# A two-layer decoder on eight cores: early identity, inputs over two queues, cross maxima over two banks, and last steps by 128 tokens

### What is the reference?

```python
x = x + _L0_attn_ref(_layernorm(x), ...)            # window of 32, 16 heads of 8, rope, RMS-normed q and k
x = x + _L0_xattn_ref(_layernorm(x), ctx_1024, ...) # cross attention to 77 context tokens
x = x + _L0_ffn_ref(_layernorm(x), ...)             # gelu, 512 wide
x = x + _L1_attn_ref(_layernorm(x), ...)            # linear attention, causal, gate, layernorm
x = x + _L1_xattn_ref(_layernorm(x), ctx_1024, ctx_1024, mask, ...)
x = x + _L1_ffn_ref(_layernorm(x), ...)

def _L1_ffn_ref(x, ...):
    base = x @ W_base + b_base
    h = relu(einsum('btd,ndh->nbth', x, W_enc) + b_enc)
    recon = einsum('nbth,nhd->nbtd', h, W_dec) + b_dec
    losses = mean((recon - x)**2, axis=(2, 3))      # one number for each expert and batch row
    adp = connected_idx[argmin(losses, axis=0)]
    mid = relu(x @ W_down[adp] + b_down[adp])
    return base + mid @ W_up[adp] + b_up[adp]
```

### What does the change do?

Half 1 of `X` and pack_a from its cos table on are issued from ScalarE's queue, ahead of its first table load; the identity is a transfer of its own behind half 0 of `X`, and packs c, d and e are issued once the first half's keys are done. The filling products at the start are 8 and 3 instead of 10 and 4, and elsewhere they are added, taken out or moved; in all there are 80 instead of 72. `cross_maxima` reduces two banks in one instruction. In the last block half 1's transposes, copies, encoder products and Relus are done in two steps of 128 tokens, in other banks, and each of the two Gram banks is signalled by itself.

```diff
-        bank = [[ctx.enter_context(nc.psum_tensor(f"bank{b}{i}", [P, 512], F32)) for i in range(4)]
-                for b in range(NB)]
+        banks = [ctx.enter_context(nc.psum_tensor(f"banks{b}", [P, 4, 512], F32)) for b in range(NB)]
+        bank = [[banks[b][:, i, :] for i in range(4)] for b in range(NB)]
...
-            for b in HALVES:
-                sp.dma_start(X[b][:, :, :], d["x"][T * b:T * (b + 1)].rearrange("(c p) e -> p c e", p=P)).then_inc(x_in[b], 16)
-            sp.dma_start(packs["a"][0][:, 0:first], d["pack_a"][:, 0:first]).then_inc(pack_in["a"], 16)
-            sp.dma_start(packs["a"][0][:, first:], d["pack_a"][:, first:]).then_inc(tables_in, 16)
+            sp.dma_start(X[0][:, :, :], d["x"][0:T].rearrange("(c p) e -> p c e", p=P)).then_inc(x_in[0], 16)
+            sp.dma_start(packs["a"][0][:, 0:P], d["pack_a"][:, 0:P]).then_inc(ident_in, 16)
+            sp.dma_start(packs["a"][0][:, P:first], d["pack_a"][:, P:first]).then_inc(pack_in["a"], 16)
...
+            sp.wait_ge(k_done[0], 1)
             for key in ("c", "d", "e"):
...
+            def second_inputs():
+                first = columns(PACK_A)[0]["cos"][0]
+                act.dma_start(X[1][:, :, :], d["x"][T:2 * T].rearrange("(c p) e -> p c e", p=P)).then_inc(x_in[1], 16)
+                act.dma_start(packs["a"][0][:, first:], d["pack_a"][:, first:]).then_inc(tables_in, 16)
...
+            def copy_last(c):
+                act.wait_ge(xnT_ps[1], LN_F1 + 1 + c)
+                act.activation(xnT[1][:, WIN + P * c:WIN + P * (c + 1)], bank[1][LAST_XNT[c]][:, tok(c)], ACT.Copy,
+                               accum_out=x_sum[:, 1 + c:2 + c]).then_inc(xnT_done[1], 1)
...
             def encode(b):
-                act.wait_ge(enc_ps[b], 1)
                 for c in range(NC):
+                    act.wait_ge(enc_ps[b], c + 1 if b else 1)
...
             def cross_maxima(b, l, c):
...
-                for g in range(NG):
-                    dve.wait_ge(xa_ps[b], (NG * NC + 1) * l + NG * c + g + 1)
-                    dve.tensor_reduce(shift[b][:, c, g, 0:GH], bank[b][g][:, 0:GK].rearrange("p (h k) -> p h k", k=S2),
-                                      AX.X, ALU.max).then_inc(xa_max[b], 1)
+                for g in (0, 2):
+                    dve.wait_ge(xa_ps[b], (NG * NC + 1) * l + NG * c + g + 2)
+                    dve.tensor_reduce(shift[b][:, c, g:g + 2, 0:GH],
+                                      banks[b][:, g:g + 2, 0:GK].rearrange("p g (h k) -> p g h k", k=S2),
+                                      AX.X, ALU.max).then_inc(xa_max[b], 2)
...
             def start_warm():
-                pe.wait_ge(zeros_set, 1)
-                keep_warm(bank[0][0], WARM_START)
-                pe.wait_ge(x_in[0], 16)
-                keep_warm(bank[0][0], 4)
-                pe.wait_ge(pack_in["a"], 16)
+                pe.wait_ge(constants_set, ZEROS_SET)
+                keep_warm(bank[0][0], WARM_START)
+                pe.wait_ge(ident_in, 16)
...
+            def transpose_last(c):
+                pe.wait_ge(xn_done[1], NC * LN_F1 + c + 1)
+                pe.transpose(bank[1][LAST_XNT[c]][:, tok(c)], norm_target(1, LN_F1, c), ident).then_inc(xnT_ps[1], 1)
...
+            def last_encoder(c):
+                pe.wait_ge(xnT_done[1], X_LN[LN_F1] + c)
+                pe.matmul(halves(bank[1][LAST_ENC[c]])[:, c, :], xnT[1][:, WIN + P * c:WIN + P * (c + 1)], w("e", "w_enc"),
+                          start=False, stop=True, skip_group_check=True).then_inc(enc_ps[1], 1)
...
             start_warm()
+            keep_warm(bank[0][0], 3)
             transpose_xn(0, LN_ATT0)
-            keep_warm(bank[0][1], 1)
+            keep_warm(bank[0][1], 2)
             transpose_xn(1, LN_ATT0)
...
-            keep_warm(bank[1][0], 5)
+            keep_warm(bank[1][0], 3)
             transpose_shift(0, 0)
+            keep_warm(bank[0][1], 6)
             transpose_xn(1, LN_X0)
...
             encoder_bias(0)
+            keep_warm(bank[0][0], 1)
             cross_output(1, 1)
-            keep_warm(bank[0][0], 1)
+            keep_warm(bank[0][0], 2)
             transpose_xn(0, LN_F1)
-            keep_warm(bank[0][2], 2)
-            encoder_bias(1)
-            encoders(0)
-            transpose_xn(1, LN_F1)
+            last_bias(0)
+            last_bias(1)
+            encoders()
+            transpose_last(0)
+            transpose_last(1)
             gram(0)
-            encoders(1)
+            last_encoder(0)
+            last_encoder(1)
             gram(1)
             own_down()
```

More of the change, by code:

```diff
@@ L61 @@
 MASKED = -1e30
-WARM_START = 10
+WARM_START = 8
 def part(r):
@@ L206, in decoder_kernel @@
         loss_gram = sb("loss_gram", [P, 2])
-        x_sum = sbs("x_sum", [P, 1])
+        x_sum = sb("x_sum", [P, 1 + NC])
+        x_total = sb("x_total", [P, 1])
         loss_bias = sb("loss_bias", [P, NE])
@@ L220, in decoder_kernel @@
         mid_s = sb("mid_s", [P, NPE, P])
-        x_in, stored = sems("x_in"), sem("stored")
+        x_in, stored, ident_in = sems("x_in"), sem("stored"), sem("ident_in")
         pack_in = {key: sem(f"pack_{key}_in") for key in packs}
@@ L226, in decoder_kernel @@
         SMALL = 16 * 7
-        eps_set, ones_set, zeros_set = sem("eps_set"), sem("ones_set"), sem("zeros_set")
-        pad_zero = sem("pad_zero")
+        constants_set = sem("constants_set")
+        ZEROS_SET, EPS_SET, PADS_SET, ONES_SET = 1, 4, 6, 8
         v_room, x_one, shift_set, stack_set = (sems(n) for n in ("v_room", "x_one", "shift_set", "stack_set"))
@@ L284, in decoder_kernel @@
         NOW = slice(WIN, WIN + T)
+        GRAM_BANK = (1, 0)
+        LAST_XNT, LAST_ENC = (0, 3), (2, 1)
         def tok(c):
@@ L333, in _ @@
         def _(pool):
-            pool.memset(zeros[:, :], 0.0).then_inc(zeros_set, 1)
+            pool.memset(zeros[:, :], 0.0).then_inc(constants_set, 1)
             for i, value in enumerate((1e-5, 1e-6, 4e-5)):
[L336 to L340, removed]
+                pool.memset(eps[:, i:i + 1], value).then_inc(constants_set, 1)
+            pool.memset(xnT_row[:, 0:WIN], 0.0).then_inc(constants_set, 1)
+            pool.memset(kT_row[:, 0:WIN], 0.0).then_inc(constants_set, 1)
+            pool.memset(ones[:, :], 1.0).then_inc(constants_set, 1)
+            pool.memset(ones_b[:, :], 1.0).then_inc(constants_set, 1)
             for b in HALVES:
@@ L399, in own_features @@
             def own_features(b):
-                pool.wait_ge(xnT_done[b], X_LN[LN_F1])
+                pool.wait_ge(xnT_done[b], X_LN[LN_F1] + b)
                 pool.tensor_tensor(ownT_parts[b][:, :, :], xnT[b][:, NOW].rearrange("p (c t) -> p c t", c=NC),
@@ L438, in rsqrt_ln @@
                 if (b, ln) == (0, LN_ATT0):
-                    act.wait_ge(eps_set, 3)
+                    act.wait_ge(constants_set, EPS_SET)
                 act.wait_ge(stats_done[b], 2 * NC * (ln + 1))
@@ L450, in copy_xnT @@
                 if ln == LN_F1:
-                    act.activation(xnT[b][:, NOW], bank[b][0][:, 0:T], ACT.Copy, accum_out=x_sum[b][:, 0:1]
+                    act.activation(xnT[b][:, NOW], bank[b][0][:, 0:T], ACT.Copy, accum_out=x_sum[:, 0:1]
                                    ).then_inc(xnT_done[b], 1)
@@ L580, in encode @@
             def encode(b):
-                act.wait_ge(enc_ps[b], 1)
                 for c in range(NC):
+                    act.wait_ge(enc_ps[b], c + 1 if b else 1)
                     act.activation(hx[b][:, c, :].rearrange("p (n x) -> p n x", n=2)[:, :, 0:P],
-                                   halves(bank[b][1])[:, c, :].rearrange("p (n h) -> p n h", n=2), ACT.Relu
+                                   halves(bank[b][LAST_ENC[c] if b else 2])[:, c, :].rearrange("p (n h) -> p n h", n=2), ACT.Relu
                                    ).then_inc(enc_done[b], 1)
@@ L590, in middle @@
                 for j in range(NPE):
-                    act.activation(mid[:, j, :], bank[1][2][:, tok(j)], ACT.Relu, bias=w("e", "b_down")[:, j:j + 1]
+                    act.activation(mid[:, j, :], bank[1][3][:, tok(j)], ACT.Relu, bias=w("e", "b_down")[:, j:j + 1]
                                    ).then_inc(mid_done, 1)
@@ L599, in pick_middle @@
                                    ).then_inc(mid_picked_act, 1)
+            second_inputs()
             log_exp_tables()
@@ L722, in _ @@
             square_x(1)
-            copy_xnT(1, LN_F1)
+            copy_last(0)
+            copy_last(1)
             encode(1)
@@ L964, in loss_terms @@
                 for b in HALVES:
-                    dve.wait_ge(xnT_done[b], X_LN[LN_F1])
+                    dve.wait_ge(xnT_done[b], X_LN[LN_F1] + b)
                     dve.wait_ge(xsq_done[b], 1)
-                dve.tensor_tensor(x_sum[0][:, :], x_sum[0][:, :], x_sum[1][:, :], ALU.add).then_inc(loss_step, 1)
+                dve.tensor_reduce(x_total[:, :], x_sum[:, :], AX.X, ALU.add).then_inc(loss_step, 1)
                 dve.wait_ge(loss_step, 1)
```

(71 more changed lines are left out.)

### Where does the old version spend its time?

One profiled execution on the slowest core, in us unless ns is written; L12 is line 12 of the kernel. 1 busy time (PEld: TensorE's weight loads), 2 busy tenths in 40 slices (PEclk: granted clock), 3 DMA queues, 4 the chain that ended last, 5 costly groups with the idle time before them and its releaser, 6 DMA issues.

```text
span 143.0 us, 3354 instructions; the slowest of 8 cores (141.6 to 143.0 us)
## 1 busy us (share of the span) xinstructions
PE 129.4 (90%) x1352; PEld 88.1 (62%) x1352; DVE 88.8 (62%) x261; ACT 78.7 (55%) x181; POOL 20.8 (15%) x55
## 2 busy tenths in 40 slices
PE   6999999989877999999889788998996999999890
PEld 2266766947654665679668555785664755456760
DVE  0608999393896875645875776846796961644240
ACT  3235438359615968896939684021814979723150
POOL 8300000002004200202000364000102000134500
PEclk9999999999999999999999999999999999999999
DMA  3999692000000000000000000000000000000000
GB/s 68 200 310 322 208 342 102 5 0 5 2 0 0 5 0 0 5 0 0 0 0 0 5 2 5 0 5 5 0 0 0 0 0 5 0 2 2 0 0 23
DMA packets 2340, 5.81 MB, mean 41 GB/s; under 512 B 507, under 2 KB 1300, under 8 KB 2068
## 3 DMA queue, kind: packets, MB, share of 16 engines
q1 hardware_dynamic: 2324, 5.59, 12.7%
HBM read 5.52 MB, written 0.07 MB: 39 GB/s over the span
## 4 chain that ended last, share of the span: by engine, by line
PE 76%; DVE 13%; ACT 5%; issue 2%; POOL 0%; DVEq 0%; ACTq 0%; POOLq 0%
PE bank L1168 12%; PE bank L1151 9%; PE bank L1340 5%; PE bank L1361 4%; PE bank L1349 4%; PE bank L1163 3%; DVE shift L879 3%; PE bank L1318 3%; PE bank L1172 3%; PE bank L1452 3%; PE bank L1514 3%; PE bank L1231 3%; PE bank L1246 2%; DVE win_probs L928 2%; PE bank L1431 2%
## 5 line engine op out<-in xcount | busy, mean ns | idle before, releaser
L1151 PE MATMUL bank<-zeros 128*128 128x512 bf16 x72 | 22.9, 428 | 1.3 <-POOL zeros L334 1.3
L360 POOL TENSOR_TENSOR X<-X,rows 128x256 f32<-128x256 f32 x6 | 4.4, 726 | 75.3 <-DVE xn L755 75.3
L441 ACT ACTIVATE lnv<-mv,eps 128x2 f32<-128x2 f32 x14 | 4.1, 296 | 20.1 <-DVE mv L750 20.0
L879 DVE TENSOR_REDUCE shift<-bank 128x4 f32<-128x308 f32 x32 | 12.9, 470 | 1.0 <-PE bank L1318 0.9
L1151 PEld LDWEIGHTS bank<-zeros 128*128 128x128 bf16 x72 | 7.4, 112 | 7.9 <-issue 3.7
L1340 PE MATMUL bank<-q_stack,k_stack 100*103 100x256 f32 (+1 forms) x48 | 10.0, 313 | 0.0
L870 DVE SCALAR_TENSOR_TENSOR q_stack<-bank,pack_b,q_stack 32x256 fp32r<-32x256 f32 x16 | 7.1, 477 | 4.5 <-ACT q_stack L512 4.4
L760 DVE TENSOR_TENSOR X<-X,bank 128x256 f32<-128x256 f32 x10 | 4.2, 420 | 8.2 <-PE bank L1172 7.0
L1168 PE MATMUL bank<-xnT_row,pack_b 128*128 128x256 f32 x32 | 7.9, 388 | 1.2 <-ACT xnT_row L454 0.9
L1340 PEld LDWEIGHTS bank<-q_stack,k_stack 100*103 100x103 f32 (+1 forms) x48 | 6.5, 169 | 3.5 <-ACT probs L525 1.5
L525 ACT ACTIVATE probs<-bank,mask_col 103x512 f32<-103x512 f32 (+1 forms) x12 | 7.8, 683 | 1.4 <-PE bank L1340 1.3
(11 more groups left out here) (206 smaller groups left out, 274.9 us busy)
## 6 DMA issues: line engine op xcount, KB each, us to landing
pack_b<-in_pack_b SPq DMA_DIRECT2D x1, 1272.5 KB, 11.3
pack_e<-in_pack_e SPq DMA_DIRECT2D x1, 1038.5 KB, 14.4
pack_a<-in_pack_a SPq DMA_DIRECT2D x1, 709.5 KB, 7.8
pack_c<-in_pack_c SPq DMA_DIRECT2D x1, 514.0 KB, 11.1
pack_d<-in_pack_d SPq DMA_DIRECT2D x1, 481.0 KB, 12.4
pack_a<-in_pack_a SPq DMA_DIRECT2D x1, 400.0 KB, 5.6
pack_m<-in_pack_m SPq DMA_DIRECT2D x1, 328.0 KB, 8.6
X<-in_x SPq DMA_DIRECT2D x2, 128.0 KB, 3.2
```

The lines of the kernel that those rows point to most:

```text
L879: dve.tensor_reduce(shift[b][:, c, g, 0:GH], bank[b][g][:, 0:GK].rearrange("p (h k) -> p h k", k=S2), AX.X, ALU.max).then_inc(xa_max[b], 1)
L1151: pe.matmul(target[:, :], zeros[:, 0:P], zeros[:, :], start=True, stop=True)
```

### How long did it take before?

| | before |
|---|---|
| time, median of 3 | 145.25 us (145.25 to 145.44) |
| the profiled execution's own time | 144.75 us |
| its span on the slowest core | 143.0 us (cores 141.6 to 143.0) |
| TensorE products, busy | 129.4 us, 90% of the span |
| VectorE, busy | 88.8 us, 62% |
| ScalarE, busy | 78.7 us, 55% |
| GpSimd, busy | 20.8 us, 15% |
| chain that ended last | TensorE 76%, VectorE 13%, ScalarE 5% |
| filling products (line 1151) | 72, mean 428 ns, 9.1% of the chain |
| granted TensorE clock | 0.997 to 1.000 on the eight cores |

### What was predicted before the run?

TensorE was taken to hold 76% of the chain of waits, so most of an earlier start should reach the end. The terms 0.9 + 0.2 + 0.5 - 0.4 gave 1.2 us saved: 144.05 us, range 142.9 to 145.5.

### Did it help?

Slower: a run takes 2.1% more time than it did.

The change made the kernel slower: 148.44 us, median of 6 runs (147.42 to 149.24), against 145.34 us for the kernel before in the same series; the ratio is 1.021, 95% interval 1.016 to 1.026.

What follows compares the result with a forecast made beforehand.

Steps and rivals of the forecast that it cites:

- lands at about 7.4 as it does now: At the start: the rest of pack_a still lands at about 7.4 us, so the first projection starts 0.9 us earlier.
- strongest way to the other side: At the start: tables on ScalarE's queue delay the rest of pack_a a microsecond; 147.1 us at worst; slower overall had 0.19.
- The early identity: At the start: with the identity loaded by itself, filling products end near 6.1 us; two transposes then take about 0.9 us.
- The fillers inside the kernel: Behind the start: 11 more filling products at 0.24 us each, most falling into waits; charged 0.4 us.
- The maxima: Cross maxima: two reductions of two banks save roughly 0.2 us a set; only some sets end a wait, 0.2 us in all.
- The last block: At the end: by 128 tokens, the first block's Relu runs under the second encoder product, saving 0.5 us.
- The earlier start of VectorE on the gram: At the end: it brings nothing, since own_down and own_base stand before the losses on TensorE.

### Why was the prediction wrong?

The prediction was 144.05 us, faster by 1.2 us, with a range of 142.9 to 145.5 us; the kernel took 148.44 us.

**The main cause.** The change puts pack_a from its cos table on (the tables, 709.5 KB) on ScalarE's queue, issued at 1.26 us, and leaves the weights of the first projections (336 KB) on SyncE's queue, issued at 1.73 us behind half 0 of X and the identity. Both queues move over the same time, and the tables land first, near 7.9 us, the weights near 10.3 us on the slowest core; before, the weights landed at 7.3 us. So the first projection starts at 10.49 us on the mean of the cores and not at 8.47. With the loads and the fillers at the start alone changed, the kernel was slower by 2.7%; with these put back and all else kept, it was 0.6% faster than before; with only the tables moved back behind the weights on SyncE's queue and all else of the change kept, 1.0% faster (143.76 us). The last one shows that it is the tables on a queue of their own, and neither the splitting of pack_a nor the second queue as such. The Trainium skill, on the page "DMA: Bandwidth & Descriptors", section "Queues, rings and completion order", says that each DMA engine takes turns between the queue rows that have work, packet by packet. The landing times agree with that: the larger transfer, alone on its queue after 128 KB, overtook the smaller one that stood behind others; the turns themselves are not seen in these runs.

**The step that failed: that the rest of pack_a "lands at about 7.4 as it does now".** The prediction let the first projection start 0.9 us earlier, on the condition that the rest of pack_a lands when it did before. It lands 3 us later on the slowest core, and the term was -2.0 us and not +0.9. The condition could have been doubted: the tables had stood behind the weights in one queue, and the DMA engines were already moving 310 to 342 GB/s in three of the slices of the load. The prediction's own strongest way to the other side named this rival, and put the weights only one microsecond late.

The early identity, the first half of the same term, was missed too. The transposes were to start near 6.1 us; on the eight cores they started at 5.99 to 9.54 us, 7.48 on the mean, no earlier than before (7.47), as the identity's 64 KB landed as late as 8.2 us. The first two, put at about 0.9 us, took 0.38 to 0.64. With only the tables moved back, the transposes started at 5.85 us on the mean and the first projection at 7.92: that is 0.55 us earlier than before, and not 0.9, although the condition on the weights was then nearly met (they landed at 7.4 to 8.2 us). On six of the eight cores the second half's transposes, which stand ahead of the projection in TensorE's order, still waited 0.30 to 0.87 us for VectorE.

**The step that was missing: the clock.** No term of the prediction had a price for a wait of TensorE. On the slowest core TensorE stood idle 2.61 us for the weights, and then the granted clock was 0.50 (1.2 GHz) from 10 to 16 us: the first eight projections took 3.78 us and not 1.97. From the first projection to the end this core needed 136.6 us, where three cores whose first eight took 1.99 us needed 133.6. That is 3.0 us, and the metric takes the slowest core. It is the price in the profiled run: four of the other cores lost 0.8 to 1.7 us, and in half of the six runs the slowest core's mean clock was 0.988 or more; what held those cores back, no trace shows. The Trainium skill's page "TensorE: Matmul & The Clock Gate", section "HAM oscillation — how this bites in real kernels", describes the same chain in a loop, a wait for a DMA after which the engine goes on at half clock; the trace agrees on three of the eight cores, with 0.50. The fewer fillers at the start, 11 for 14, are not the cause by themselves: with the tables moved back and the same 11 fillers, the granted clock was 0.997 to 1.000 and the first eight projections took 1.90 to 1.99 us on every core.

**The fillers inside the kernel: right in kind, half in size.** The prediction charged 0.4 us for 11 more fillers behind the start, most of them in waits. On cores at the upper level the new placing costs 0.9 us: with the old fillers put back, the part from the first projection to the end fell from 133.6 to 132.7 us. Four of them stand ahead of the linear attention's products, whose wait before was only 0.36 us for VectorE, and cost about 0.4 us there. By the timed ratios of the two kernels (0.994 and 0.990) the price is 0.4%, 0.6 us, with intervals that overlap.

**The maxima: right in sum.** 0.2 us were forecast, from 0.2 us a set. A set of four reductions fell from 1.64 us to 1.50 us with two, 0.14 us. On core 3 the second cross attention's maxima of half 0 began 2.39 us later than before and ended 2.13 us later, so 0.26 us came back there, part of it from the fillers beside them. Without the new loads and fillers, everything up to the first gram gained 0.24 us on the core compared.

**The last block: right.** 0.5 us were forecast from the Relu of one block running under the other's encoder product. The gap before the second gram fell from 0.57 to 0.14 us, 0.43 us. The earlier start of VectorE on the gram brought nothing more: on core 3 the first gram to the end moved from 2.14 to 1.72 us behind, all of it in that gap. Maxima and last block together, without the new loads and fillers: 133.4 us became 132.7. The kernel was then 1.0% faster, 1.4 us, twice what these cores show; where the other 0.7 us come from stays open.

**The sum, by the slowest core of each profile.** The first projection came 2.0 us later, the low clock cost 3.0 us, all else changed cost 0.2 us, and the profiled core of before had waited 1.1 us longer for its last store than the other seven did: 2.0 + 3.0 + 0.2 - 1.1 = 4.1 us, against 146.9 - 143.0 = 3.9 us of span.

### What carries over to other kernels?

Here the order on one queue worked as a priority: with the tables behind the weights they landed after them (10.0 against 7.3 us before), and on a second queue they landed ahead of them (7.9 against 10.3). So a large transfer that is needed late is better kept in the same queue, behind the small one that TensorE waits for. When loads are moved, write the bytes that must land ahead of each consumer, before and after; an early first piece is worth nothing if the next one it needs comes later. A wait near the start costs its own length and, on some cores, time at the lower clock behind it. The length of the wait did not tell which: after 1.99, 2.61 and 2.76 us of idle TensorE three cores fell to 0.50, after 1.91 us one did not, and with the loads alone changed one did not after 2.33 us. The slowest core was not the one with the longest wait.

### What was not expected of the hardware?

The same small transfer landed at very different times on the eight cores. The identity, 64 KB, issued at 1.23 us in the changed kernel, took 3.5 us on core 5 and 7.0 us on core 0, where TensorE's three fillers waited for it and the first transposes started only at 9.54 us. The timeline and the transfers of core 0 (its first five projections close the timeline):

```profile
8.28 1.46 PE L1169 MATMUL banks<-zeros 128*128 128x512 bf16 x3 [3.37 <-DMA pack_a<-in_pack_a]
9.54 0.63 PE L1179 MATMUL banks<-pack_a,xn 128*128 128x128 f32 x2
...
11.24 2.12 PE L1188 MATMUL banks<-xnT_row,pack_a 128*128 128x256 f32 x5
```

```profile
pack_a<-in_pack_a SPq DMA_DIRECT2D x1, 64.0 KB, 7.0
```

Here the load meant to come early, at 8.2 us, came later than the whole first part of pack_a, which had released the transposes at 7.18 to 7.91 us on the eight cores before. On this core the weights had landed at 10.6 us, and the first projection waited for TensorE's own late transposes; its five products of 0.42 us each (0.25 us on cores 2, 3 and 4) are at the lower level. With the tables behind the weights, the first projections of all eight cores lie within 0.69 us (7.54 to 8.23); with the tables on their own queue, within 1.27 us (9.97 to 11.24).

The page's granted clock reads near 1.0 at the very start of both kernels, while the fillers there take 0.43 us each, nearly twice what seven of them take later (0.24 us each, 1.69 us in all, in the second cross attention of the kernel before). For the first microseconds the durations tell the level that TensorE runs at, and the column of the clock does not. So it is on the two cores that read 1.000 and yet took 2.77 and 3.31 us for the first eight projections: TensorE had stood idle 3.37 and 2.76 us for the identity, and its products were still at the start's slow rate at 11.24 and 10.63 us, when the projections began.
